# A six-layer decoder kernel: side steps split and retabulated, five evacuations moved to VectorE, filler matmuls ahead of twelve waits

## The chip, the cores and the metric

The kernel runs on one core of a Trainium2 chip. It has a matrix engine (TensorE, PE in the profile), whose weight loads are a row of their own (PEld), a vector engine (VectorE, DVE), an activation engine (ScalarE, ACT), a general engine (GpSimd, POOL) and SyncE (SP), which here issues all transfers. Each engine runs its own list of instructions in order; semaphores tie the lists together. The metric is the device time in microseconds (us), lower is better.

## What is computed

The input x is (2, 512, 128) in f32: batch B = 2, 512 tokens, width 128. Six layers are added to it one after the other, each on a layer norm of x:

```python
x = x + _L0_attn_ref(_layernorm(x), ...)      # self-attention, one head of 128
x = x + _L0_xattn_ref(_layernorm(x), ctx, mask, ...)   # cross-attention, 16 heads of 8, 77 keys
x = x + _L0_ffn_ref(_layernorm(x), ...)       # 8 experts, the best 2 of each token count
x = x + _L1_attn_ref(_layernorm(x), ...)      # retention, 16 heads of 8, gated
x = x + _L1_xattn_ref(_layernorm(x), ctx, ctx, _lenS2, ...)  # attention, 77 past + 512 new keys
x = x + _L1_ffn_ref(_layernorm(x), ...)       # 512 hidden units with a sine of theta + 0.1 h
```

The text calls them layers 0 to 5. In layer 4 every one of the 16 heads has scores of 512 by 589, a softmax over them and a product with the values. In layer 3 the scores are weighted by a decay, divided by the clipped sum of their absolute values, and each head's output is normalised.

## The kernel before

The kernel writes each engine's list by hand. The two halves of the batch, b = 0 and b = 1, are two streams of work. For each layer `begin(l, b)` holds the norm and the projections, `bulk(l, b)` the long part (attention, experts, retention, heads) and `end(l, b)` the output projection and the residual. These are generators, and a `yield` ends one step. `weave` joins them: while the bulk of one batch half runs as the main stream, the `end` and `begin` steps of the other half are put between its steps as side steps. `merge` does this with a table of `ORDER`: entry 0 says how many side steps go ahead of the main stream, entry k + 1 how many go behind its step k. There is a table for each engine and each stretch: "rise" (layers 0 to 2, where batch 1 follows batch 0), (2, 1), (3, 0), (3, 1), (4, 0), (4, 1) named after the bulk that is the main stream, and "close". A table says only in which order an engine meets its work. When the work runs is set by the semaphores.

All matmuls write PSUM tiles. There are four banks `one0` to `one3` and two double banks `pair0` and `pair1`. `claim(pe, key, ring)` takes the next bank of a ring for the tile `key`, and makes PE wait until whoever read the bank's last tile has drained it. The reader waits on `filled`, and increments `drained`. Most tiles are copied out by `evac` on ACT (line 1419), some on DVE.

The pieces that the text speaks of:

- The norm. DVE makes statistics (`statistics`, lines 976 and 979), POOL makes veps = variance + eps (line 1675) and rstd = veps to the power of -1/2 (line 1676), DVE makes xn (line 986), PE transposes it (tile `xT`, line 452), ACT copies it to xnT, and the projections read xnT (line 457 and 462).
- Layer 0's attention (`self_attention` on PE): four score tiles, then four transposed tiles of probabilities (`pT`), then all of P.V into the tile `o`.
- Layer 1 needs the context's keys and values; their projections and the small DVE operations on them (lines 1064, 1000, 1068) are `context()`, a part of batch 1's stream.
- Retention (layer 3): per head n of 32, a diagonal tile `dg` (line 839; DVE multiplies it by a triangle at line 1318 and ACT takes the absolute value at line 1634) and a tile `of` in a double bank with the blocks off the diagonal (lines 843 to 845). `of` goes to one of four buffers Aoff with its absolute value: even n on ACT (line 1639), odd n on DVE (line 1325). The fourth buffer lies in the tensor `params`, and so is printed as params. `far_sums` (line 856) and `near_sums` (lines 869, 872) sum them up in the tile `nt`.
- Heads (layer 4): for eight groups j of four heads, ten score tiles of 128x1024 go through Exp on ACT (line 1436) and into the tile `ov` (line 558). The maxima are made ahead of time: PE makes score tiles (lines 528 and 530), DVE reduces them (line 1026, tensors Mn and Mp). Finished `ov` tiles are copied to PT by ACT.
- Behind the heads: `oT` is transposed (line 919), DVE divides by the sums (lines 1349, 1350), PE transposes once more into `onT` (line 926) and projects (line 462); then follow the residual (line 994), the last norm and the feed-forward layer: tiles f1 (line 457), a range reduction and a product with the sine on DVE (`wrap`, `mix`), Sin and Relu on ACT, and y (line 738).

## Time and profile before

| | us |
|---|---|
| median of three runs | 448.06 |
| lowest and highest | 446.47, 448.44 |
| the profiled execution | 451.48 |
| its span, from the first to the last instruction | 449.6 |
| mean granted clock of PE in it | 0.958 |

### The profile page before, as it was taken

How to read it: one execution, taken by the hardware profiler on the slowest of the kernel's cores; microseconds unless marked ns; L12 is line 12 of the kernel's file. 1: busy time of each engine (PE TensorE's matmuls, PEld its weight loads, DVE VectorE, ACT ScalarE, POOL GpSimd, SP SyncE). 2: the span in 40 equal slices, each digit the busy share in tenths (PEclk: the TensorE clock that was granted, in tenths of full speed). 3: DMA queues.
4: the chain of work that ended last, by engine and by line, in shares of the span. 5: the costliest groups of instructions: out<-in, count | busy, mean ns of one | idle time of the engine just before them, and what ended most of it. 6: DMA issues, size and time to landing. Idle time of an engine off the chain costs nothing.

```text
span 449.6 us, 7342 instructions
## 1 busy us (share of the span) xinstructions
PE 386.7 (86%) x2796; PEld 207.8 (46%) x2796; DVE 287.1 (64%) x684; ACT 237.6 (53%) x360; POOL 42.0 (9%) x51
## 2 busy tenths in 40 slices
PE   2958878698999899979987888779999999999666
PEld 2544634343678567856664345323323233422335
DVE  4442644663247655497569477898689999815745
ACT  2513463347332425274855642656675666698745
POOL 4921002100001100010002000110000000100020
PEclk9995996869999999999998999999999999999969
DMA  7800000000000000120100000000000000000001
GB/s 241 339 0 16 2 0 0 0 1 0 2 1 0 14 1 1 45 87 2 37 15 2 15 23 15 0 1 2 23 1 12 13 1 1 0 1 1 2 0 47
DMA packets 9127, 10.85 MB, mean 24 GB/s; under 512 B 3819, under 2 KB 8069, under 8 KB 8709
## 3 DMA queue, kind: packets, MB, share of 16 engines
q1 hardware_dynamic: 9093, 10.39, 7.1%
q8 instruction: 22, 0.36, 0.3%
q14 instruction: 12, 0.10, 0.1%
HBM read 7.45 MB, written 0.52 MB: 18 GB/s over the span
## 4 chain that ended last, share of the span: by engine, by line
PE 66%; DVE 17%; ACT 9%; issue 4%; DMA 1%; POOL 1%; SPq 0%; DVEq 0%; ACTq 0%; POOLq 0%
PE one L558 7%; PE one L786 6%; PE pair L539 6%; DVE Mn L1026 5%; PE one L457 4%; PE one L530 4%; PE pair L800 3%; PE one L800 3%; PE one L462 2%; PE one L856 2%; PE one L473 2%; PE one L528 2%; PE one L452 2%; PE pair L462 2%; PE pair L601 2%
## 5 line engine op out<-in xcount | busy, mean ns | idle before, releaser
L1436 ACT ACTIVATE big<-pair 128x1024 f32<-128x1024 f32 (+1 forms) x80 | 79.4, 1023 | 35.6 <-PE pair L539 35.0
L1026 DVE TENSOR_REDUCE Mn<-one 128x1 f32<-128x512 f32 x128 | 80.6, 681 | 11.5 <-PE one L530 11.3
L530 PE MATMUL one<-kw,qst 128*128 128x512 f16 x128 | 42.7, 383 | 7.4 <-DVE Mn L1026 6.5
L558 PE MATMUL one<-big,vst 128*32 128x512 f32 (+1 forms) x320 | 42.6, 605 | 1.4 <-ACT PT L1419 1.3
L539 PE MATMUL pair<-qst,kw 128*128 128x512 f16 x128 | 37.5, 380 | 0.7 <-DVE qst L1038 0.6
L786 PEld LDWEIGHTS one<-params,big 128*128 128x128 f32 x256 | 30.8, 192 | 3.6 <-issue 2.9
L1634 ACT ACTIVATE big<-big 128x512 f32<-128x512 f32 x32 | 19.9, 630 | 22.3 <-DVE big L1318 22.3
L786 PE MATMUL one<-params,big 128*128 128x128 f32 x256 | 31.0, 275 | 0.0
L1675 POOL TENSOR_SCALAR veps<-mv 128x4 f32<-128x4 f32 x12 | 3.2, 263 | 271.2 <-DVE mv L979 271.2
L530 PEld LDWEIGHTS one<-kw,qst 128*128 128x128 f16 x128 | 12.3, 97 | 34.9 <-DVE Mn L1026 21.1
L1318 DVE TENSOR_TENSOR big<-one,params 128x512 f32<-128x512 f32 x32 | 21.5, 683 | 10.4 <-PE one L839 10.1
L1459 ACT ACTIVATE big<-pair 77x512 f32<-77x512 f32 x32 | 18.1, 590 | 14.7 <-PE pair L601 14.5
L452 PE MATMUL one<-params,xn 128*128 128x128 f32 x48 | 10.3, 348 | 18.1 <-DVE xn L986 10.0
L1303 DVE TENSOR_TENSOR big<-one,big 128x512 f32<-128x512 f32 x24 | 15.4, 684 | 16.1 <-PE one L819 16.1
L457 PE MATMUL one<-xnT,params 128*128 128x512 f32 x38 | 22.5, 718 | 1.9 <-ACT xnT L1419 1.8
L1618 ACT ACTIVATE big<-pair,params 128x512 f32<-128x512 f32 x17 | 11.4, 683 | 22.1 <-DVE big L1303 22.1
L1419 ACT ACTIVATE xnT<-one 128x512 f32<-128x512 f32 x12 | 7.1, 595 | 28.8 <-PE one L452 28.8
L528 PE MATMUL one<-kbd,qst 128*128 128x308 f16 x55 | 16.7, 313 | 4.1 <-DVE Mx L1026 2.9
L528 PEld LDWEIGHTS one<-kbd,qst 128*128 128x128 f16 x55 | 5.4, 99 | 31.2 <-DVE Mn L1026 14.1
L539 PEld LDWEIGHTS pair<-qst,kw 128*128 128x128 f16 x128 | 11.5, 98 | 16.7 <-ACT big L1436 5.2
L986 DVE TENSOR_SCALAR xn<-X,mv,rstd 128x128 f32<-128x128 f32 x48 | 13.4, 341 | 7.6 <-POOL rstd L1676 7.5
L473 PE MATMUL one<-hi,halves 128*128 128x512 f16 (+1 forms) x37 | 14.2, 396 | 4.4 <-DVE lo L1000 3.7
(296 smaller groups left out, 771.1 us busy)
## 6 DMA issues: line engine op xcount, KB each, us to landing
kw<-kst SPq DMA_DIRECT2D x64, 32.0 KB, 1.9
params<-par_dram SPq DMA_DIRECT2D x1, 1408.0 KB, 13.8
params<-par_dram SPq DMA_DIRECT2D x1, 1116.0 KB, 9.2
params<-par_dram SPq DMA_DIRECT2D x1, 1024.0 KB, 11.0
params<-par_dram SPq DMA_DIRECT2D x1, 904.0 KB, 4.6
halves<-half_dram SPq DMA_DIRECT2D x1, 800.0 KB, 7.8
params<-par_dram SPq DMA_DIRECT2D x1, 526.0 KB, 14.4
X<-x_dram SPq DMA_DIRECT2D x2, 256.0 KB, 3.0
```

The costliest lines, as they stand in the source:

```text
L457: pe.matmul(t.ap[:, 0:n], w, xnT[:, b] if rhs is None else rhs, start=True, stop=True).then_inc(t.filled, 1)
L473: pe.matmul(o, half_of(names[0])[:, s * 128:(s + 1) * 128], hi[:, b, which, src], start=True, stop=False)
L528: pe.matmul(t.ap[:, 0:G * KC], q, kbd[:, b, s], start=True, stop=True).then_inc(t.filled, 1)
L530: pe.matmul(t.ap, q, kw[:, j % KR, g], start=True, stop=True).then_inc(t.filled, 1)
L539: mm = pe.matmul(t.wide[0:nk, i], keys, qst[:, b, s], start=True, stop=True)
L558: mm = pe.matmul(t.ap[32 * g:32 * g + 32], window(vst[0:nk, b, k], 4 * g + s), big[0:nk, 2 * buf + g % 2], start=first, stop=last)
L786: mm = pe.matmul(y.ap[:, c * 128:(c + 1) * 128], big[:, buf, c * 128:(c + 1) * 128], par_of("c_w2")[:, (2 * e + hf) * 128:(2 * e + hf + 1) ...
L800: pe.matmul(t.ap, w, xnT[:, b], start=True, stop=True).then_inc(t.filled, 1)
L1026: v.tensor_reduce(dst, src, AX.X, ALU.max).then_inc(t.drained, 1)
L1318: v.tensor_tensor(big[:, n % 8].rearrange("p (c q) -> p c q", c=NC), t.ap.rearrange("p (c q) -> p c q", c=NC), par_of("d_tri").unsqueeze(1 ...
L1436: a.activation(big[0:nk, 2 * buf:2 * buf + 2], t.wide[0:nk], ACT.Exp, scale=SCALE).then_inc(t.drained, 1)
L1634: a.activation(big[:, 8 + n % 8], big[:, n % 8], ACT.Abs).then_inc(absd_ready, 1)
```

## The change

Six things change.

1. `claim` puts matmuls without use behind the bank's wait and ahead of the first real one: `AWAKE` names twelve tiles and how many, 61 in all. Each multiplies 128 columns of the constant f16 tile `still` (all ones, a memset on DVE) with its 512 columns into the bank just claimed; the real matmul overwrites it. The 22 at ("xT", 0, 0), the first tile of the kernel, stand ahead of the wait for the first parameters.
2. Five evacuations go from ACT to DVE: the `ov` tiles of groups 5, 6 and 7, xT of (5, 0) and onT of (4, 0).
3. Of the 32 Aoff evacuations in retention DVE keeps n = 3, 7, ..., 31; the other eight that it had go to ACT.
4. veps goes from POOL to DVE, behind a wait on the aggregate.
5. Layer 0's P.V is made by `attend` block by block, each block one step behind the transposes of the next.
6. Side steps with two or more operations on DVE and ACT are split by more `yield`s, and all tables of `ORDER` are new.

```diff
     ("pe", "rise"): (
...
-    ("pe", 3, 1): (0, 0, 0, 0, 2, 1, 1, 4, 1, 1, 6, 4, 0, 2, 2, 2, 2),
...
+    ("pe", 3, 1): (0, 0, 0, 0, 1, 1, 0, 0, 0, 0, 0, 1, 19, 1, 2, 0, 3),
...
+AWAKE = {
+    ("mT", "b", 5): 1, ("nq", 1, 0): 3, ("onT", "e", 1): 3, ("ov", "b", 3): 1, ("ov", "b", 7): 1, ("stk",
+    "d", 1, 0): 2, ("xT", 0, 0): 22, ("xT", 1, 1): 2, ("xT", 2, 1): 1, ("xT", 3, 1): 3, ("xT", 5, 1): 19,
+    ("y", 5, 0): 3
 }
...
@@ -251,6 +257,8 @@
...
+            for _ in range(AWAKE.get(key, 0)):
+                pe.matmul(t.ap, still[:, 0:128], still[:, :], start=True, stop=True)
             return t
...
@@ -359,6 +368,8 @@
...
+        OFF_ON_DVE = range(3, 2 * H, 4)
+        OV_ON_DVE = (5, 6, 7)
...
@@ -445,8 +456,10 @@
...
+                    pe.wait_ge(still_ready, 1)
+                t = claim(pe, ("xT", l, b), ring[b])
+                if l == 0 and b == 0:
                     pe.wait_ge(par_in[0], 16)
-                t = claim(pe, ("xT", l, b), ring[b])
...
@@ -757,16 +770,23 @@
...
-                    yield
-                ready(("v", 0, b))
-                t = claim(pe, ("o", 0, b), ring[b])
-                for c in range(NC):
-                    ready(("pT", b, c))
-                    for k in range(NC):
-                        mm = pe.matmul(t.ap[:, c * 128:(c + 1) * 128], PT[:, b * NC + c, k * 128:(k + 1) * 128],
-                                       vtok[:, b, k], start=(k == 0), stop=(k == NC - 1))
-                mm.then_inc(t.filled, 1)
-                yield
+                    if c:
+                        attend(b, c - 1)
+                    yield
+                attend(b, NC - 1)
+                yield
+
+            def attend(b, c):
+                if c == 0:
+                    ready(("v", 0, b))
+                    claim(pe, ("o", 0, b), ring[b])
+                t = tiles[("o", 0, b)]
+                ready(("pT", b, c))
+                for k in range(NC):
+                    mm = pe.matmul(t.ap[:, c * 128:(c + 1) * 128], PT[:, b * NC + c, k * 128:(k + 1) * 128],
+                                   vtok[:, b, k], start=(k == 0), stop=(k == NC - 1))
+                if c == NC - 1:
+                    mm.then_inc(t.filled, 1)
...
@@ -968,6 +988,7 @@
...
+            v.memset(still[:, :], 1.0).then_inc(still_ready, 1)
...
@@ -977,7 +998,8 @@
...
-                ins.then_inc(stats_ready[b], 1)
+                link(ins)
+                v.tensor_scalar(veps[:, b], mv[:, b, :, 1], LN_EPS, None, ALU.add).then_inc(stats_ready[b], 1)
...
@@ -1039,6 +1061,8 @@
...
+                    if n == 2 and j - 1 in OV_ON_DVE:
+                        values_copy(j - 1)
...
@@ -1050,6 +1074,12 @@
...
+                if b == B - 1 and B * SL - 1 in OV_ON_DVE:
+                    values_copy(B * SL - 1)
+
+            def values_copy(j):
+                t = full(("ov", "e", j))
+                v.tensor_copy(oT[:, j // SL, j % SL], t.ap).then_inc(t.drained, 1)
...
@@ -1067,11 +1097,11 @@
...
-                yield
+                    yield
                 for b in range(B):
                     dve.wait_ge(kadd_ready[b], 1)
                     context_rows("b", b)
-                yield
+                    yield
...
@@ -1120,6 +1150,9 @@
...
+                if (l, b) == (5, 0):
+                    t = full(("xT", l, b))
+                    v.tensor_copy(xnT[:, b], t.ap).then_inc(t.drained, 1)
...
@@ -1179,13 +1212,13 @@
...
+                    yield
                     for which in range(2):
                         dve.wait_ge(hi_ready[b], 4 + which)
                         dve.wait_ge(rot_ready, 2 * b + which + 1)
                         v.tensor_tensor(lo[:, b, which, 0:S], rot[:, b, which], hi[:, b, which, 0:S],
                                         ALU.subtract).then_inc(lo_ready[b], 1)
-                    yield
-                    yield
+                        yield
...
@@ -1208,7 +1241,8 @@
...
-                    for _ in range(6):
+                        yield
+                    for _ in range(5):
                         yield
...
@@ -1317,7 +1351,7 @@
...
-                    if n % 2:
+                    if n in OFF_ON_DVE:
                         t = full(("of", j, g))
...
@@ -1352,6 +1386,9 @@
...
+                    if (l, b) == (4, 0):
+                        t = full(("onT", tag, b))
+                        v.tensor_copy(onT[:, b], t.ap).then_inc(t.drained, 1)
...
@@ -1436,7 +1473,7 @@
...
-                    if n == 2 and j >= 1:
+                    if n == 2 and j >= 1 and j - 1 not in OV_ON_DVE:
                         evac(("ov", "e", j - 1), oT[:, (j - 1) // SL, (j - 1) % SL])
...
@@ -1444,8 +1481,6 @@
...
-                if b == B - 1:
-                    evac(("ov", "e", B * SL - 1), oT[:, B - 1, SL - 1])
...
@@ -1482,7 +1517,8 @@
...
-                evac(("xT", l, b), xnT[:, b])
+                if (l, b) != (5, 0):
+                    evac(("xT", l, b), xnT[:, b])
...
@@ -1504,21 +1540,22 @@
...
+                    yield
                     t = full(("gate", b))
                     a.activation(th[b].rearrange("p c d -> p (c d)"), t.ap, ACT.Tanh, scale=0.5).then_inc(th_ready, 1)
+                    yield
...
                         a.activation(hi[:, b, which, 0:S], rot[:, b, which], ACT.Identity).then_inc(hi_ready[b], 1)
-                    yield
+                        yield
...
+                    yield
                     for s in range(SL):
                         evac(("stk", "d", b, s), kst[:, b, s])
-                        if s % 2:
-                            yield
+                        yield
...
@@ -1527,16 +1564,15 @@
...
                     high(("kT", l, b), b, hi[:, b, 1, 0:S], tiles[("kT", l, b)].ap, 0.0)
+                    yield
                     high(("qT", l, b), b, hi[:, b, 0, 0:S], tiles[("qT", l, b)].ap, 0.0)
                     yield
                     for s in range(SL):
                         evac(("stk", "e", b, s), kst[:, b, s], bias=par_of("kconst"))
-                        if s % 2:
-                            yield
+                        yield
...
@@ -1632,7 +1669,7 @@
...
-                    if n % 2 == 0:
+                    if n not in OFF_ON_DVE:
...
@@ -1650,7 +1687,7 @@
...
-                    if l in (1, 4) and n == 2:
+                    if l in (1, 4) and n == 2 and (l, b) != (4, 0):
                         evac(("onT", "b" if l == 1 else "e", b), onT[:, b])
...
@@ -1672,7 +1709,6 @@
...
-                link(p.tensor_scalar(veps[:, b], mv[:, b, :, 1], LN_EPS, None, ALU.add))
                 p.tensor_tensor(rstd[:, b], veps[:, b], neghalf[:, 0:NC], ALU.pow).then_inc(rstd_ready[b], 1)
...
```

What the new tables do is shown at three places. The first is DVE between layer 0's output and layer 1's projections of batch 0. Before:

```order
L994 TENSOR_TENSOR X<-one1,R 128x512
L1064 TENSOR_SCALAR kadd<-mask_u,params 128x77
L1000 SCALAR_TENSOR_TENSOR lo<-one3,params,hi 128x77
L1068 TENSOR_TENSOR vst<-pair1,params 77x16x8
L1064 TENSOR_SCALAR kadd<-mask_u,params 128x77
L1000 SCALAR_TENSOR_TENSOR lo<-pair1,params,hi 128x77
L1068 TENSOR_TENSOR vst<-pair0,params 77x16x8
L976 BN_STATS bn<-X 128x6 x4
L979 BN_AGGR mv<-bn 128x2 x4
L986 TENSOR_SCALAR xn<-X,mv,rstd 128x128 x4
```

And now:

```order
L1016 TENSOR_TENSOR X<-one1,R 128x512
L997 BN_STATS bn<-X 128x6 x4
L1000 BN_AGGR mv<-bn 128x2 x4
L1002 TENSOR_SCALAR veps<-mv 128x4
L1008 TENSOR_SCALAR xn<-X,mv,rstd 128x128 x4
L1094 TENSOR_SCALAR kadd<-mask_u,params 128x77
L1022 SCALAR_TENSOR_TENSOR lo<-one3,params,hi 128x77
L1098 TENSOR_TENSOR vst<-pair1,params 77x16x8
L1094 TENSOR_SCALAR kadd<-mask_u,params 128x77
L1022 SCALAR_TENSOR_TENSOR lo<-pair1,params,hi 128x77
L1098 TENSOR_TENSOR vst<-pair0,params 77x16x8
```

The six operations kadd, lo and vst, twice each, stood ahead of the statistics and now stand behind xn.

The second is DVE at the beginning of retention, batch 0 (`big<-one` is the triangle product of a head, `Aoff<-pair` and `params<-pair` the evacuations of `of`). Before:

```order
L1318 TENSOR_TENSOR big<-one0,params 128x512
L1318 TENSOR_TENSOR big<-one1,params 128x512
L1325 TENSOR_SCALAR Aoff1<-pair1 128x768
L1318 TENSOR_TENSOR big<-one2,params 128x512
L1318 TENSOR_TENSOR big<-one0,params 128x512
L1325 TENSOR_SCALAR params<-pair1 128x768
L976 BN_STATS bn<-X 128x6 x4
L979 BN_AGGR mv<-bn 128x2 x4
L1318 TENSOR_TENSOR big<-one1,params 128x512
L1318 TENSOR_TENSOR big<-one2,params 128x512
```

And now:

```order
L1352 TENSOR_TENSOR big<-one0,params 128x512
L1352 TENSOR_TENSOR big<-one1,params 128x512
L1352 TENSOR_TENSOR big<-one2,params 128x512
L997 BN_STATS bn<-X 128x6 x4
L1000 BN_AGGR mv<-bn 128x2 x4
L1002 TENSOR_SCALAR veps<-mv 128x4
L1352 TENSOR_TENSOR big<-one0,params 128x512
L1359 TENSOR_SCALAR params<-pair1 128x768
L1352 TENSOR_TENSOR big<-one1,params 128x512
L1352 TENSOR_TENSOR big<-one2,params 128x512
```

Two evacuations in four heads became one, the statistics of batch 1 go one head earlier, and veps is new.

The third is PE from onT of layer 4, batch 1, to the end (the rows are onT, y of (4, 1), xT of (5, 1), the four f1 tiles, and y of (5, 0) and (5, 1)). Before:

```order
L926 MATMUL pair0<-params,Osb 128x128 x4
L462 MATMUL pair1<-params,qT 128x128 x4
L452 MATMUL one0<-params,xn 128x128 x4
L457 MATMUL one1<-xnT,params 128x512
L457 MATMUL one2<-xnT,params 128x512
L457 MATMUL one3<-xnT,params 128x512
L457 MATMUL pair0<-xnT,params 128x512
L738 MATMUL one2<-params,PT 128x128 x16
L738 MATMUL pair1<-params,PT 128x128 x16
```

And now:

```order
L261 MATMUL pair0<-still 128x512 x3
L946 MATMUL pair0<-params,Osb 128x128 x4
L475 MATMUL pair1<-params,qT 128x128 x4
L261 MATMUL one0<-still 128x512 x19
L465 MATMUL one0<-params,xn 128x128 x4
L470 MATMUL one1<-xnT,params 128x512
L470 MATMUL one2<-xnT,params 128x512
L470 MATMUL one3<-xnT,params 128x512
L470 MATMUL pair0<-xnT,params 128x512
L261 MATMUL one2<-still 128x512 x3
L751 MATMUL one2<-params,PT 128x128 x16
L751 MATMUL pair1<-params,PT 128x128 x16
```

The filler matmuls (`still`) stand ahead of three tiles, the 19 ahead of the transposes of xn.

## Rows read from the trace of the kernel before

**Rows 1.** The page, part 1: busy time, share of the span, instructions.
```profile
PE 386.7 (86%) x2796; PEld 207.8 (46%) x2796; DVE 287.1 (64%) x684; ACT 237.6 (53%) x360; POOL 42.0 (9%) x51
```

**Rows 2.** Busy time by stage: stretch, its length, busy of each engine, granted clock.
```profile
97.00:190.00 93.00, 89.51 (x537) 60.56 (x536) 47.20 (x130) 39.24 (x71) 3.31 (x6) 1.00 0.03 7
190.00:282.00 92.00, 79.21 (x1070) 48.38 (x1069) 66.10 (x132) 51.55 (x87) 5.90 (x9) 0.98 0.08 24
282.00:310.00 28.00, 22.55 (x121) 7.87 (x119) 26.57 (x67) 17.17 (x18) 3.83 (x5) 1.00 0.00 1
310.00:395.00 85.00, 83.31 (x482) 28.99 (x480) 73.67 (x152) 56.14 (x66) 1.27 (x2) 1.00 0.03 7
395.00:419.00 24.00, 23.09 (x137) 6.53 (x132) 10.18 (x19) 20.14 (x23) 1.09 (x1) 1.00 0.00 0
```

**Rows 3.** Timeline of the start: start, length, engine, line, tiles, count, [wait].
```profile
8.11 1.97 PE L452 MATMUL one<-params,xn 128*128 128x128 f32 x8 [8.11 <-DMA params<-par_dram]
...
9.91 3.28 PE L457 MATMUL one<-xnT,params 128*128 128x512 f32 x4
...
14.96 1.88 PE L457 MATMUL pair<-xnT,params 128*128 128x512 f32 x4
```

**Rows 4.** Timeline from layer 0 to layer 1 of batch 0.
```profile
29.22 0.31 DVE L1064 TENSOR_SCALAR kadd<-mask_u,params 128x77 f32<-128x77 uint8 x1
...
30.48 0.86 DVE L976 BATCH_NORM_STATS2 bn<-X 128x6 f32<-128x128 f32 x4
...
33.79 1.16 PE L452 MATMUL one<-params,xn 128*128 128x128 f32 x4 [5.22 <-DVE xn L986]
...
39.81 0.63 PE L474 MATMUL one<-lo,halves 128*128 128x512 f16 x1
...
40.23 0.63 PE L473 MATMUL one<-hi,halves 128*128 128x512 f16 x1
```

**Rows 5.** Busy time of four stretches at the lower granted clock (columns of rows 2).
```profile
33.20:43.30 10.10, 7.94 (x31) 3.99 (x32) 2.82 (x7) 3.61 (x6) 1.33 (x2) 0.50 0.10 18
70.60:77.30 6.70, 5.91 (x27) 4.00 (x26) 3.04 (x12) 0.84 (x2) 1.26 (x1) 0.50 0.00 0
87.60:97.80 10.20, 8.99 (x35) 5.51 (x36) 6.44 (x25) 3.57 (x7) 0.00 (x0) 0.50 0.01 2
...
428.50:435.70 7.20, 4.59 (x8) 2.24 (x9) 1.64 (x6) 3.00 (x5) 2.48 (x2) 0.53 0.00 0
```

**Rows 6.** What PE waited for, 44 to 97: total, times, longest.
```profile
PE one L528 <- DVE Mx L1026: 2.9, 5, 0.9
PE one L473 <- DVE lo L1000: 1.6, 1, 1.6
```

**Rows 7.** Groups of 190 to 282: the far blocks' evacuations, DVE and ACT.
```profile
L1639 ACT ACTIVATE Aoff<-pair 128x768 f32<-128x768 f32 x16 | 12.8, 801 | 9.7 <-PE one L856 9.7
...
L1325 DVE TENSOR_SCALAR Aoff<-pair 128x768 int32<-128x768 int32 x8 | 7.6, 952 | 2.1 <-PE one L856 2.1
```

**Rows 8.** What PE waited for: 190 to 282, then 282 to 310.
```profile
PE pair L843 <- ACT Aoff L1639: 4.9, 5, 1.7
...
PE pair L843 <- DVE params L1325: 1.2, 1, 1.2
...
PE one L530 <- DVE Mn L1026: 4.4, 8, 1.7
```

**Rows 9.** Timeline of the tail, batch 1 from the last norm to the feed-forward.
```profile
427.80 0.64 POOL L1675 TENSOR_SCALAR veps<-mv 128x4 f32<-128x4 f32 x1 [31.26 <-DVE mv L979]
...
428.51 1.39 POOL L1676 TENSOR_TENSOR rstd<-veps,neghalf 128x4 f32<-128x4 f32 x1
...
430.43 1.16 PE L452 MATMUL one<-params,xn 128*128 128x128 f32 x4 [4.77 <-DVE xn L986]
...
432.27 4.58 PE L457 MATMUL one<-xnT,params 128*128 128x512 f32 x6 [0.69 <-ACT xnT L1419]
```

**Rows 10.** Line 1676 on POOL, all twelve: duration ns min/median/max.
```profile
L1676 POOL TENSOR_TENSOR rstd<-veps,neghalf x12: 1037/1037/1386, 5.4 to 428.5; 128x4 f32<-128x4 f32 x12
```

35 lines of the change are left out of this document (18 added, 17 removed), and 29 rows, old and new, of the table ORDER.

## The prediction

> **What bounds the kernel now.** I read the page's busy shares first: PE is busy for 386.7 of 449.6 us, DVE for 287.1, ACT for 237.6 [rows 1]. A share is a mean over unlike stages, so I read the busy time by stage next [rows 2]. From 97 to 190 us (experts), 310 to 395 and 395 to 419 (the cached heads) PE is busy for 89.5 of 93, 83.3 of 85 and 23.1 of 24 us: there nothing but less PE work helps. From 190 to 282 (retention, with the next layer's projections) PE is busy for 79.2 of 92, and the waits name who holds it up: evacuations of the off-diagonal scores into Aoff, 4.9 us on ACT and 1.2 us on DVE [rows 8]. From 282 to 310 DVE is busy for 26.6 of 28 us and PE waits 4.4 us for its maxima [rows 2, 8]. What is left are the places where every engine follows one chain: the start, the norm between layer 0 and layer 1, and the tail. Last I read the granted clock. In four long stretches it stands at 0.50, the 1.2 GHz level, and PE is busy for most of each [rows 5]. At the start the clock column reads 1.00, yet four passes of the 128x512 projection take 3.28 us at 9.91 and 1.88 us at 14.96 [rows 3]; so the first 5 us ran at the lower level too.
>
> **The start.** PE waits for the first parameters until 8.11 us [rows 3]. Now 22 matmuls on a constant tile (dummies, below) stand ahead of that wait. Their own wait is for a DVE memset at the head of DVE's list, which is over long before 8.11; I put their start at about 1.2 us, an estimate: the order has only that memset ahead of it. One f16 pass of 512 columns is 0.42 us at the low clock (40.23 less 39.81 [rows 4]), so half of it, 0.21, at 2.4 GHz. Before, PE matmuls ran slow from 8.11 to 13.2 and at full rate at 14.96 [rows 3]. If they are slow for 5.1 us here too, these are 12 of the 22, and 5.1 + 10 x 0.21 = 7.2 us end at 8.4. They overshoot the wait by 0.3. Gain: 3.28 - 1.88 = 1.4 on the four passes, and of the 1.97 us of transposes (half of it 1.0, but gated by xn) I take 0.4. Sum **-1.6** (bounds: 0, and -2.4). The interleaving of P.V with the transposes of P in layer 0 moves the same PE work in a stretch without long waits: 0.
>
> **Layer 0 to layer 1, batch 0.** Between the residual and the statistics DVE ran six small context operations, from 29.22 to 30.48: 1.26 us on the chain that PE waited 5.22 us for [rows 4]. They now stand behind xn. But their projections on PE now stand behind the transposes as well, and on ACT the two `hi` evacuations of the context stay ahead of xnT; so xnT waits for two projections more, about 1.0 us. I take **-0.3** (bounds 0 and -1.26). In all twelve norms veps moves from POOL (0.23 us) to DVE behind a wait on DVE's own aggregate. It saves a queue's handling and adds a self-wait: 0 to -0.1 each, hidden or not; I take 0, with the DVE time (12 x 0.2 = 2.4 us) lying where DVE has slack except at 282 to 310.
>
> **The clock from 28 to 98 us.** Three stretches, 33.2 to 43.3, 70.6 to 77.3 and 87.6 to 97.8, have 7.9, 5.9 and 9.0 us of PE busy at 0.50 [rows 5]. Without the falls at most half of that, 11.4 us, could go; part of it is under waits for DVE and ACT. Five dummies stand in this region, by ones and twos, ahead of `ov`, `xT` and `mT` claims; each costs at most 0.21 (1.1 us in all) if its wait is too short. Before the first fall PE had waited 5.22 us; this wait shrinks to about 4, and what follows is as thin as before, so I expect that fall again. For the other two I take a fifth of their 7.4 us: **-1.5** (bounds +1.1 and -7.4).
>
> First the row, then the rule. From 44 to 97 us the longest wait of PE was 1.6 us [rows 6], so at 70.6 and 87.6 the clock fell in a merely thin stretch. The Trainium skill, "TensorE: Matmul & The Clock Gate", section "HAM oscillation — how this bites in real kernels", lays the fall to an idle gap between matmul bursts that is long enough. By that rule single dummies ahead of short waits buy nothing and this term is 0; by the row it can be up to -7.4. It is a rival below.
>
> **Experts, 97 to 190.** PE idles for 3.5 us [rows 2]. Finer side steps can close some: **-0.3** (0 to -2).
>
> **Retention and first heads, 190 to 310.** Before, DVE took every second Aoff evacuation, 16 x 0.95 = 15.2 us; now every fourth, 8. ACT gets eight more at 0.80 [rows 7]. DVE: 66.1 - 7.6 = 58.5 of 92; ACT: 51.6 + 6.4 = 58.0. The load is even, and neither is the bound by its sum. PE's idle time over the two stages is 12.8 + 5.4 = 18.2 us [rows 2]; the gain can't exceed it, and eight evacuations off DVE are worth at most 7.6. DVE is the late engine from 282, and the 19 side steps that PE now runs in a row in batch 1's retention hand DVE its first maxima in one piece ahead of that stretch. Against it: five of six Aoff waits of PE were on ACT already. I take somewhat under half of 7.6, **-3.5** (bounds +9.6, below, and -7.6). Six dummies and more (`xT` of 3,1, `stk`, `nq`) add at most 8 x 0.21 = 1.7, inside these bounds.
>
> **Heads, 310 to 419.** PE is the bound; three ov evacuations, one onT and one xnT leave ACT for DVE, which has 10.2 of 24 us busy in the last stage while ACT has 20.1 [rows 2]. Only small waits of PE can go: **-0.6** (+0.5 to -1.5).
>
> **The tail.** Behind the last residual two feed-forward operations on DVE ran beside POOL, where veps took 0.64 us and rstd 1.39 [rows 9], against a median of 1.04 for rstd [rows 10]. All four now stand ahead of the residual, and veps is on DVE: -0.7. For that the first of them stands ahead of the head division and delays the residual by about 0.3. PE waits 4.77 us for xn; 19 dummies at 0.21 are 4.0 us, just inside, and PE goes on at 2.4 GHz: the transposes lose 0.4 of 1.16, and two passes for the first f1 tile 0.8 of 1.7 (six passes took 4.58 [rows 9]); then ACT has its next tile at once, -0.3. Of three dummies ahead of y of batch 0 the wait for a PSUM bank covers most. Sum -0.7 + 0.3 - 0.4 - 0.8 - 0.3 = **-1.9** (bounds +0.5 and -3).
>
> **Sum.** -1.6 - 0.3 - 1.5 - 0.3 - 3.5 - 0.6 - 1.9 = -9.7. The profiled execution took 451.48 us (span 449.6 and 1.9 around it) and lies 3.4 above the median of 448.06; I take the terms from its rows and the sum off the median: **438.4 us**. Its own range is 434.5 to 442.
>
> **Rivals.** *Only the ends pay.* Start and tail are single chains; in the middle one wait is traded for another: -3.5, so 444.6. For it: PE is at 96 to 98% in three stages. Against it: 18.2 us of idle PE in the other two. *The short dummies change nothing.* The clock falls at 70.6 and 87.6 as before, since a matmul of 0.2 us ahead of a short wait leaves the stretch as thin: 438.4 + 1.5 = 439.9. The Trainium skill's rule above would have it so. *The clock holds from 28 to 98.* The first fall goes (3.2 of its 4.0) and 5.0 instead of 1.5 from the others: 438.4 - 3.2 - 3.5 = 431.7. *ACT becomes what PE waits for in retention (slower).* Five waits for ACT's Aoff cost 4.9 us, 1.0 each, the longest 1.7 [rows 8]. If each of the eight moved evacuations makes a wait of 1.2 us, that is +9.6 instead of -3.5: 451.5. It turns the whole change into a loss from 6.2 / 8 = 0.8 us each. Against it: ACT had 40 us free in that stage. *The constant tile doesn't lift the clock.* 22 x 0.42 = 9.2 us from 1.2 end at 10.4 (+2.3), and 19 x 0.42 = 8.0 overrun the tail's 4.77 by 3.2: 438.4 + 1.6 + 2.3 + 1.9 + 3.2 = 447.4, no change. It decides at 0.31 us for each at the start.
>
> **How the numbers follow.** Likeliest case 0.48; ends only 0.18; short dummies without effect 0.12; clock holds 0.11; ACT late 0.07; no lift 0.04. About 0.5% (2.2 us) is what a measurement can tell from no change. Faster: 0.48 + 0.12 + 0.11 and most of 0.18 (a quarter of it could end above 445.8): 0.85. Same 0.08, slower 0.07. The range for 8 in 10 goes from 431.7 less a little, 431.5, to 445.8: it leaves out ACT late, no lift, the upper edge of "ends only" and the lower one of "clock holds", some 0.18.
>
> **What would show it.** Start: the four passes after the transposes take 1.9 us, not 3.3. Retention: PE's waits for Aoff under 4 us in all and those for maxima from 282 on near 2; over 8 us for Aoff on ACT means the slow rival. Clock: stretches at 0.50 between 28 and 98 us add up to 27.0 us before; near 20 is my case, under 10 the optimistic one. Tail: rstd at 1.04 us, the clock at 1.00 from 430 on, and 2 us less from the last residual of layer 4 to the end. Wrong would make it above all a middle that only shifts its waits, and a wait shorter than the dummies that stand in it.

## The result, and the profile of the changed kernel

The changed kernel takes **444.43 us** (median of 14 executions, 443.19 to 446.82). Beside it the kernel before ran eleven times more, and all 14 of its executions now give 450.81 us (446.47 to 454.76), 2.75 above the three that the forecast started from. The ratio is 0.9893 (95% interval 0.9871 to 0.9916): faster by 1.1% (1.4% by the medians), where 2.15% had been forecast. The profiled executions stand 7.05 us apart (451.48 and 444.43; spans 449.6 and 442.6).

All ratios here leave out the executions more than 1.5% above the fastest of their kernel and the medians don't, so the two can differ by up to a per cent.

The first reading is TensorE's granted clock. These are the busy times of stretches of the changed kernel (stretch, length, busy time and instructions of PE, PEld, DVE, ACT and POOL, clock, DMA share, GB/s): its low stretches, all of 28 to 98 us, and the tail.

```profile
29.80:36.60 6.80, 5.40 (x30) 3.81 (x30) 3.00 (x11) 1.14 (x3) 2.15 (x2) 0.52 0.02 4
87.70:91.10 3.40, 3.40 (x6) 1.56 (x6) 2.08 (x10) 0.89 (x2) 0.00 (x0) 0.52 0.00 0
289.20:292.70 3.50, 3.34 (x13) 0.76 (x14) 2.35 (x6) 0.32 (x1) 0.00 (x0) 0.55 0.01 2
421.00:436.00 15.00, 14.31 (x80) 9.11 (x79) 9.32 (x26) 9.03 (x17) 2.10 (x2) 1.00 0.00 1
28.00:98.00 70.00, 53.95 (x302) 28.82 (x303) 37.95 (x123) 32.18 (x61) 5.59 (x5) 0.93 0.02 3
```

The same 70 us of the kernel before:

```profile
28.00:98.00 70.00, 51.85 (x262) 28.87 (x261) 35.81 (x115) 27.00 (x50) 6.33 (x8) 0.80 0.02 3
```

The kernel before has 27 us of these 70 at the lower level (10.1, 6.7 and 10.2 [rows 5]), the changed kernel 10 (a clock of 0.93 over 70 us). The falls at 70.6 and 428.5 [rows 5] are gone, and so is a shorter one at 241 us that [rows 5] leave out (its row stands in the section on the forecast); those at 33.2 and 87.6 are shorter, and there is a new one at 289 us. Over the span the clock went from 0.958 to 0.985.

Next the stages, each moved by the 7 us that the changed kernel is ahead when it gets there (columns as above):

```profile
183.00:275.00 92.00, 79.41 (x1070) 47.43 (x1067) 59.35 (x124) 56.28 (x94) 5.36 (x7) 1.00 0.08 23
275.00:303.00 28.00, 21.82 (x112) 7.62 (x116) 24.99 (x64) 15.95 (x17) 3.58 (x4) 0.94 0.00 1
303.00:388.00 85.00, 83.27 (x479) 29.52 (x479) 74.03 (x146) 55.18 (x65) 1.02 (x1) 1.00 0.03 7
388.00:412.00 24.00, 23.93 (x138) 6.76 (x136) 15.12 (x35) 19.38 (x21) 1.09 (x1) 1.00 0.00 1
```

Against [rows 2], VectorE has 6.8 us less in the retention stage (59.35 after 66.10) and ScalarE 4.7 more, as the change says. TensorE's busy time there is the same, filler passes included, and its waits are no shorter: 6.8 us for Aoff where it was 4.9 + 1.2, all of it for ScalarE now, and 4.9 us for maxima where it was 4.4. The waits of TensorE in 183 to 275 and in 275 to 303 us (total, times, longest), against [rows 8]:

```profile
PE pair L863 <- ACT Aoff L1676: 6.8, 9, 1.4
...
PE one L543 <- DVE Mn L1048: 4.9, 7, 1.8
```

Start and tail in the timeline of the changed kernel (start, length, engine, line, tiles, [wait]), against [rows 3] and [rows 9]:

```profile
1.45 6.98 PE L261 MATMUL one<-still 128*128 128x512 f16 x22 [1.45 <-DVE still L991]
8.28 1.04 PE L465 MATMUL one<-params,xn 128*128 128x128 f32 x8
9.57 1.98 PE L470 MATMUL one<-xnT,params 128*128 128x512 f32 x4 [0.25 <-ACT xnT L1456]
...
31.20 1.16 PE L465 MATMUL one<-params,xn 128*128 128x128 f32 x4 [3.94 <-DVE xn L1008]
...
421.13 4.26 PE L261 MATMUL one<-still 128*128 128x512 f16 x19
423.37 0.17 DVE L1002 TENSOR_SCALAR veps<-mv 128x4 f32<-128x4 f32 x1
423.62 1.02 POOL L1712 TENSOR_TENSOR rstd<-veps,neghalf 128x4 f32<-128x4 f32 x1 [31.31 <-DVE veps L1002]
...
425.23 0.95 PE L465 MATMUL one<-params,xn 128*128 128x128 f32 x4
...
426.87 2.84 PE L470 MATMUL one<-xnT,params 128*128 128x512 f32 x6 [0.69 <-ACT xnT L1456]
```

The four passes at the start take 1.98 instead of 3.28 us; the six at the end 2.84 instead of 4.58; rstd is back at 1.02 from 1.39; and the wait for layer 1's first tile is 3.94 instead of 5.22.

To divide the 7 us I compared when the same instruction starts in both traces, and took the difference of each piece between two such landmarks:

| piece, by its last landmark | before | after | difference | forecast |
|---|---|---|---|---|
| start, to the first projection of layer 0's output | 27.41 | 26.10 | -1.31 | -1.6 |
| to layer 1's first transposes | 6.38 | 5.10 | -1.28 | -0.3 |
| to the first expert pass | 63.05 | 57.06 | -5.99 | -1.5 |
| to the first diagonal score (experts) | 93.08 | 94.61 | +1.53 | -0.3 |
| to the 13th score tile of layer 4 (retention, first heads) | 118.53 | 121.61 | +3.08 | -3.5 |
| to the end of the last values (heads) | 111.16 | 110.54 | -0.62 | -0.6 |
| to TensorE's end (tail) | 26.16 | 24.09 | -2.07 | -1.9 |

The fifth piece ends where the forecast's own stretch of 190 to 310 us ends, at a score tile with the same passes around it in both traces (before, then changed):

```profile
308.45 0.59 PE L539 MATMUL pair<-qst,kw 128*128 128x512 f16 x2
```

```profile
304.49 0.59 PE L552 MATMUL pair<-qst,kw 128*128 128x512 f16 x2
```

Between the first diagonal score and this tile TensorE has the same matmuls in both kernels, and eight filler passes more in the changed one. So the ends and the heads did what was forecast, the stretch of the clock did four times as much, and experts, retention and first heads gave 4.6 us back.

### The profile page after: what moved, and what is told of

It reads as the page before. It is cut to its first block, busy times and chain, and to the rows that moved or that the text cites. A ratio compares the mean times of both kernels' runs of the same rounds, so it can differ in the third digit from the quotient of the medians.

```text
span 442.6 us, 7460 instructions
## 1 busy us (share of the span) xinstructions
PE 392.3 (89%) x2857; PEld 207.8 (47%) x2857; DVE 285.5 (65%) x694; ACT 240.0 (54%) x363; POOL 38.2 (9%) x39
## 4 chain that ended last, share of the span: by engine, by line
PE 66%; DVE 20%; ACT 8%; issue 4%; POOL 0%; DVEq 0%; ACTq 0%; POOLq 0%
PE one L571 8%; PE one L806 6%; PE pair L552 6%; DVE Mn L1048 5%; PE one L543 4%; PE one L470 4%; PE one L261 3%; PE pair L820 3%; PE one L475 2%; PE one L820 2%; PE one L876 2%; PE one L541 2%; PE one L786 2%; PE pair L475 2%; PE pair L614 2%
## 5 line engine op out<-in xcount | busy, mean ns | idle before, releaser
L571 PE MATMUL one<-big,vst 128*32 128x512 f32 (+1 forms) x320 | 43.5, 616 | 1.2 <-ACT big L1473 0.6
L1712 POOL TENSOR_TENSOR rstd<-veps,neghalf 128x4 f32<-128x4 f32 x12 | 12.2, 1018 | 260.5 <-DVE veps L1002 260.5
L1337 DVE TENSOR_TENSOR big<-one,big 128x512 f32<-128x512 f32 x24 | 15.4, 684 | 18.7 <-PE one L839 18.7
L1494 ACT ACTIVATE big<-pair 77x512 f32<-77x512 f32 x32 | 18.1, 590 | 12.3 <-PE pair L614 12.3
L1676 ACT ACTIVATE Aoff<-pair 128x768 f32<-128x768 f32 x24 | 19.3, 806 | 9.9 <-PE one L876 9.9
L470 PE MATMUL one<-xnT,params 128*128 128x512 f32 x38 | 19.7, 634 | 1.8 <-ACT xnT L1456 1.6
L820 PE MATMUL pair<-xnT,params 128*128 128x512 f32 x34 | 18.0, 626 | 0.0
L486 PE MATMUL one<-hi,halves 128*128 128x512 f16 (+1 forms) x37 | 13.3, 370 | 4.9 <-DVE lo L1022 3.7
```

Of the source, the lines that this page charges most:

```text
L470: pe.matmul(t.ap[:, 0:n], w, xnT[:, b] if rhs is None else rhs, start=True, stop=True).then_inc(t.filled, 1)
L571: mm = pe.matmul(t.ap[32 * g:32 * g + 32], window(vst[0:nk, b, k], 4 * g + s), big[0:nk, 2 * buf + g % 2], start=first, stop=last)
L820: pe.matmul(t.ap, w, xnT[:, b], start=True, stop=True).then_inc(t.filled, 1)
L1676: a.activation(Aoff[n % 4], t.wide.rearrange("p a q -> p (a q)")[:, 0:768], ACT.Abs).then_inc(t.drained, 1)
```

## The experiments

All kernels below ran beside the kernel before on the same chip. There were three chips, and the median of the kernel before was 450.45 to 451.33 us, so medians of two kernels from different chips can differ by up to 0.9 us for that alone. The filler passes are in two kinds: the two **long groups** (22 at the start, 19 at the end) and ten **short groups** of one to three passes (20 in all).

**1. The change without its passes.**

```diff
-AWAKE = {("mT", "b", 5): 1, ... ("xT", 0, 0): 22, ... ("xT", 5, 1): 19, ("y", 5, 0): 3}
+AWAKE = {}
```

This kernel and the next three were built on the theory that the passes are the whole gain (theory A) against the rival that the new order is (theory B).

> The changed kernel with AWAKE emptied: its order, evacuations and veps are as in the change, only the 61 filler matmuls are gone. Theory A (the clock is most of the gain: the fillers at both ends give about 3.5 us and the short ones the 17 us less of low clock between 28 and 98 us, some 4 to 5 us): this kernel takes about as long as the kernel before, 448 to 450 us, ratio to it near 1.00, and the clock stands at 0.50 for 25 us or more between 28 and 98 us again. Rival B (the new order of layers 0 to 2 made that stretch shorter and denser by itself): only the ends come back, 3.5 us, so 447 to 448 us, and low clock between 28 and 98 us stays near 10 us.

Measured: 450.77 us (449.02 to 451.77), ratio 1.0019 (0.9991 to 1.0047). All that the change does beside the passes is worth nothing without them. The low clock in 28 to 98 us is 20 us in its trace, between what the two theories wanted. Its 28 to 98 us and its tail:

```profile
28.00:98.00 70.00, 53.03 (x281) 29.92 (x281) 37.53 (x122) 27.60 (x53) 5.59 (x5) 0.85 0.02 3
425.00:438.00 13.00, 7.83 (x20) 4.16 (x21) 6.27 (x20) 5.75 (x11) 2.11 (x2) 0.61 0.00 1
```

It isn't idle work, though. This kernel reaches the first diagonal score at 187.40 us, 2.5 ahead of the kernel before (189.92), and loses it again: its retention takes 86.81 us from the first to the last diagonal score, with a fall of the clock at 263, where the kernel before takes 83.70.

**2. The long groups alone, on the kernel before.**

```diff
+AWAKE = {("xT", 0, 0): 22, ("xT", 5, 1): 19}
```

> The kernel before with the 22 filler matmuls ahead of the first parameters and the 19 ahead of the last norm's transposes, and nothing else. If the two ends are worth what the two traces show (1.5 us up to the first output projection, about 1.0 us of the tail, the other 1 us of which comes from the order of the feed-forward steps): 2.5 us less than the kernel before, ratio 0.994. If the ends' gain is taken back in the middle (same order, later clock falls): ratio above 0.998.

Measured: 447.73 us (443.29 to 451.21), ratio 0.9942 (0.990 to 0.9983). The profiled execution, at 443.29 the fastest of the twelve, shows 28 to 98 us at a clock of 0.93, although no instruction between the two groups had changed:

```profile
28.00:98.00 70.00, 52.38 (x299) 27.25 (x299) 36.87 (x118) 32.55 (x61) 6.32 (x8) 0.93 0.02 3
```

**3 and 4. One half of the new order taken back.** The change, with passes, but the order, tables and evacuations of layers 2 to 5 as before (3), or those up to layer 1 as before (4).

```diff
-    ("pe", 3, 1): (0, 0, 0, 0, 1, 1, 0, 0, 0, 0, 0, 1, 19, 1, 2, 0, 3),
...
-        OFF_ON_DVE = range(3, 2 * H, 4)
-        OV_ON_DVE = (5, 6, 7)
...
-    ("pe", "rise"): (
```

> The changed kernel with the part from layer 2 of batch 1 on as before: old tables for all stretches but the rise, no split steps there, every second Aoff evacuation on DVE, all five evacuations on ACT. Fillers, veps on DVE, and the new rise stay. Theory C (the new late part costs about 2.4 us between the end of the experts and the last ov, and gives 1 us back in the tail): 1 to 2 us faster than the changed kernel, 442.5 us, ratio 0.986. Rival D (the late part's loss in the one trace is the clock fall at 289 us, which comes and goes): within 0.5 us of the changed kernel, or slower by up to 3.5 us if the late part gives what was forecast.

> The changed kernel with the rise (layers 0 to 2) as before: old tables there, P.V in one block, context operations in one step; fillers, veps and the new late part stay. If the new rise order carries the 6 us that the traces show from 28 to 137 us: 447 to 449 us, ratio near 0.999 to 1.003. If the short fillers and the clock carry most of them: 444 to 446 us, ratio 0.991.

Measured: 445.84 us (ratio 0.9915, 0.9885 to 0.9946) and 444.37 (0.991, 0.9874 to 0.9947). By the medians neither half is worth more than 1.4 us. The theory that the late half costs time missed (442.5 expected); for the early half it was the outcome with the passes and the clock (444 to 446) that came. Both kernels keep the addition of epsilon on VectorE, which numbers 5 and 6 don't.

**5 and 6. All passes, and the short ones alone, on the kernel before.**

```diff
+AWAKE = {("mT", "b", 5): 1, ... ("xT", 0, 0): 22, ... ("xT", 5, 1): 19, ("y", 5, 0): 3}
```

> The kernel before with all 61 passes without use at their twelve waits, and nothing else: order, tables, splits and evacuations are those of before. Theory 'the passes are the whole gain': the time of the changed kernel, 443.5 to 445.5 us, ratio 0.985 to 0.991, low clock in the trace under 20 us of the span. Rival 'the new order carries part of it' (the split side steps shorten the waits in which the clock falls): 446.5 to 448.5, between the 447.73 of the two long groups alone and the changed kernel.

> The kernel before with the ten short groups of one to three passes (20 passes in all), and neither the 22 at the start nor the 19 at the end. Theory 'a few passes in a short wait keep the clock up between 36 and 98 us': about 3.3 us below before (what is left of 444.4 after the 447.7 of the long groups, from 450.4), so 446.5 to 448, the stretch at the end (428 to 436) at the low clock as before. Rival 'short groups change nothing, the long ones alone work and the rest is chance of a run': 450 to 451, ratio 0.998 to 1.002.

Measured: 448.72 us (446.41 to 451.59; ratio 0.9994, 0.9953 to 1.0036) and 453.08 (447.58 to 454.65; 1.0044, 0.9993 to 1.0095). Both expectations missed, number 5 by 0.2 us over its rival's range. On the old order the short groups are no gain: by the medians, each against the kernel before beside it, they cost 1.8 us alone and 0.2 on top of the long groups (-2.5 after -2.7). Yet in the trace of number 6 the low clock in 28 to 98 us is less than in the trace of before, with the short groups alone:

```profile
28.00:98.00 70.00, 52.43 (x289) 27.62 (x288) 37.87 (x121) 31.22 (x59) 6.33 (x8) 0.90 0.02 3
```
Theory A was too simple as well: the passes need some part of the rest.

**7. The long groups alone, on the changed kernel.**

```diff
-    ("mT", "b", 5): 1, ("nq", 1, 0): 3, ("onT", "e", 1): 3, ("ov", "b", 3): 1, ("ov", "b", 7): 1,
...
+    ("xT", 0, 0): 22, ("xT", 5, 1): 19
```

> The changed kernel with the long groups alone (22 at the start, 19 at the end); its ten short groups are left out. If the short groups are what the first runs leave for them: 3 us above the changed kernel, 446.5 to 448, its clock between 0.960 and 0.975, and a wide spread of its runs as in the kernel before with the long groups alone (443.3 to 450.1). Rival, short groups change nothing on the new order: 444 to 445.5 and a spread of 3 us.

Measured: 445.11 us (443.65 to 448.64), ratio 0.991 (0.9867 to 0.9953). The ten short groups are worth 0.7 us by the medians, less than these runs can tell from none. They do narrow the spread (444.43 with them lies between 443.2 and 446.8).

**8. A filled wait more.** The changed kernel with 14 passes ahead of layer 1's first transposes, where TensorE waits 3.94 us.

```diff
+    ("xT", 1, 0): 14,
```

> The changed kernel with 14 passes more, at the wait of 3.94 us for layer 1's first normalized tile (27 to 31 us), behind which the clock is low from 29.8 to 36.4 in every trace so far. 14 passes of some 0.22 us are 3.0 us, so they end before the tile is there. Theory 'what falls behind an idle TensorE is kept by work without use': no low clock between 29 and 37, mean clock 0.992, and since TensorE is what is waited for in most of 31 to 37, 1.5 to 3 us off the changed kernel: 441.5 to 443. Rival 'the wait is VectorE's, and TensorE has slack behind it': the clock holds and the time stays within 0.7 us of 444.4. Rival 'the passes come late': 445 to 446.

Measured: 445.01 us (441.49 to 445.84, 6 executions), ratio 0.9897 (0.9838 to 0.9957). The profiled execution took 441.49 and shows what was meant, a wait of 0.83 (timeline) and no fall at all from 28 to 98 us (busy times):

```profile
27.23 3.19 PE L257 MATMUL one<-still 128*128 128x512 f16 x14
31.25 1.10 PE L461 MATMUL one<-params,xn 128*128 128x128 f32 x4 [0.83 <-DVE xn L1004]
```

```profile
28.00:98.00 70.00, 55.50 (x326) 28.15 (x324) 39.29 (x127) 34.31 (x65) 5.59 (x5) 1.00 0.02 3
```

The other five executions had clocks of 0.981 to 0.985 and took 443.1 to 445.8. In all six traces with these 14 passes the fall at 29 us is gone, and layer 1's first values start 24.8 us after its transposes instead of 25.3 to 26.3 in the other traces of the new early order. The median didn't follow.

**9. The split of the off-diagonal evacuations taken back.**

```diff
-        OFF_ON_DVE = range(3, 2 * H, 4)
+        OFF_ON_DVE = range(1, 2 * H, 2)
```

> The changed kernel with the evacuations of the off-diagonal scores shared as before, every second one on VectorE (16 and 16) instead of every fourth (8 and 24). My forecast's term 'eight evacuations off VectorE are worth somewhat under half of 7.6 us' gives the changed kernel plus 3.5, 447.5 to 448.5. Theory from the traces: between the first and the last diagonal score the changed kernel needs 84.55 us where the kernel before needs 83.70 with a clock fall inside it, because TensorE waits for either engine's evacuation alike (6.1 us before, 5.7 after); then the time stays within 0.7 us of the changed kernel or gets up to 1 us better, 443.5 to 445, with waits for ACT's Aoff back near 5 and for VectorE's near 1.

Measured: 449.11 us (447.05 to 450.29), ratio 0.9984 (0.9947 to 1.0021): 4.7 us over the changed kernel. The theory made from the two traces is wrong here, and the number of my forecast is the better one. Its retention takes 88.67 us instead of 84.55, all of it in the second half. About 1 us of it comes with a fall behind a wait for ScalarE's evacuation (timeline row, then the stretch behind it):

```profile
242.10 0.34 PE L863 MATMUL pair<-qst,kw 128*128 128x384 f16 x1 [1.69 <-ACT Aoff L1676]
```

```profile
243.20:247.00 3.80, 3.42 (x30) 1.47 (x30) 2.97 (x11) 1.57 (x3) 1.01 (x1) 0.55 0.00 0
```

The other 3 us come ahead of the last two heads, with a wait for VectorE's maxima and a second fall, where the changed kernel has no wait over 1 us:

```profile
268.83 0.99 PE L543 MATMUL one<-kw,qst 128*128 128x512 f16 x3 [1.74 <-DVE Mn L1048]
```

```profile
270.60:274.00 3.40, 3.40 (x43) 2.45 (x44) 1.89 (x3) 1.33 (x2) 0.00 (x0) 0.51 0.00 0
```

**10. The kernel before with all passes and one edit more, epsilon added on VectorE.**

```diff
-                ins.then_inc(stats_ready[b], 1)
+                link(ins)
+                v.tensor_scalar(veps[:, b], mv[:, b, :, 1], LN_EPS, None, ALU.add).then_inc(stats_ready[b], 1)
...
-                link(p.tensor_scalar(veps[:, b], mv[:, b, :, 1], LN_EPS, None, ALU.add))
```

> The kernel before with all 61 passes and one edit of the change more: the addition of epsilon ahead of the power is on VectorE, not on GpSimd. With the passes alone the old order took 448.7. From the traces: layer 0 to layer 1 takes 6.38 us in every trace with the addition on GpSimd and 5.10 with it on VectorE (1.28 less), and the tail from the last normalized tiles to the end 14.98 against 13.9 (1.1 less). Theory 'this one edit is what the passes need': 446.0 to 447.0, about half of what parts 448.7 from 444.4; the rest is in the retention (86.19 against 84.55). Rival, an order effect that no part has alone: 448 to 449.

Measured: 446.39 us (444.45 to 449.61), ratio 0.9922 (0.9882 to 0.9961), as expected: 2.3 us under the same kernel without the edit. Its timeline shows a part of the gap that is left. TensorE stands still for 3.02 us at 236.5 to 239.5, because VectorE runs a layer norm's statistics ahead of the evacuation that TensorE needs, and behind it the clock is low (TensorE's row, VectorE's, and the busy times of the stretch):

```profile
239.47 0.34 PE L853 MATMUL pair<-qst,kw 128*128 128x384 f16 x1 [3.02 <-DVE params L1337]
```

```profile
236.45 0.87 DVE L987 BATCH_NORM_STATS2 bn<-X 128x6 f32<-128x128 f32 x4
237.36 0.38 DVE L990 BATCH_NORM_AGGREGATE mv<-bn 128x2 f32<-128x6 f32 x4
...
238.46 0.95 DVE L1337 TENSOR_SCALAR params<-pair 128x768 int32<-128x768 int32 x1
```

```profile
240.20:247.00 6.80, 6.11 (x32) 2.38 (x24) 3.08 (x5) 2.64 (x4) 1.09 (x1) 0.55 0.00 0
```

**11. The same kernel with the new split, in the old order.**

```diff
-                    if n % 2:
+                    if n % 4 == 3:
...
-                    if n % 2 == 0:
+                    if n % 4 != 3:
```

> The kernel before with all passes and the addition of epsilon on VectorE (446.39), and now every fourth instead of every second off-diagonal evacuation on VectorE, in the order before. Undone in the changed kernel this split cost 4.7 us (449.11 against 444.43), with waits of TensorE for ACT's Aoff of 5.7 us in seven; in the old order there is a wait of 3.02 us for VectorE's evacuation at 240 us, behind which the clock is low until 248. Theory 'the split takes that wait away whatever the order': 442.5 to 444.5 and no low clock from 240 to 248. Rival 'split and tables only fit together': 446 to 449, with new waits for ScalarE. If the rival holds, my forecast's term of -3.5 for the retention was the worth of the split against a table made for it, not against the kernel before.

Measured: 444.50 us (442.38 to 445.74, 6 executions), ratio 0.9877 (0.9828 to 0.9926). The trace has a shorter wait, and the fall behind it is gone:

```profile
240.78 0.34 PE L853 MATMUL pair<-qst,kw 128*128 128x384 f16 x1 [1.68 <-DVE params L1337]
```

```profile
240.20:247.00 6.80, 4.71 (x36) 2.07 (x37) 3.54 (x9) 3.83 (x7) 1.32 (x2) 1.00 0.00 0
```

The two traces differ by 0.7 us in the retention (87.26 and 86.53), the medians by 1.9, and the two intervals overlap. This kernel has the tables and side steps of before, the passes, and two small edits, and it is as fast as the whole change (444.43).

**12 and 13. Old order from layer 2 on, 14 passes at layer 1's first tile.** Number 12 keeps the five short groups before 98 us (the second line below), number 13 has none.

```diff
-    ("nq", 1, 0): 3, ("onT", "e", 1): 3, ("stk", "d", 1, 0): 2, ("xT", 3, 1): 3, ("y", 5, 0): 3
-    ("mT", "b", 5): 1, ("ov", "b", 3): 1, ("ov", "b", 7): 1, ("xT", 1, 1): 2, ("xT", 2, 1): 1
+    ("xT", 1, 0): 14
...
-        OFF_ON_DVE = range(3, 2 * H, 4)
```

> The new order up to layer 1 and the addition on VectorE, the order before from layer 2 on; passes without use at the start (22), at the wait for layer 1's first tile (14), at five short waits before 98 us (6 in all) and at the end (19), none in retention and close. The traces give by segments: start to first diagonal score 180.1 (as with the 14 passes), to the last one 83.7 instead of 84.55 to 86.6, heads 133.0, close 2.8 instead of 3.7, tail 14.0: together 2 to 3 us under the changed kernel, 441 to 442.5. Rival 'the passes in retention hold the clock there': a fall at 230 to 250 costs as much as their absence saves, 443.5 to 445.

> As the kernel with the order before from layer 2 on, but with passes at three waits only: start (22), layer 1's first tile (14), end (19); none at the short waits. If the short groups before 98 us hold the clock, this loses 1 to 3 us against the kernel that has them (443 to 445) and its clock is lower by 0.01; if not, it is equal or 0.5 us better, since six passes of 0.21 us go.

Measured: 444.14 us (ratio 0.9866, 0.9813 to 0.9919) and 444.01 (0.9882, 0.9825 to 0.9938), six executions each. Six short passes change nothing that can be measured here. Both traces have the wait of 3.02 us at 240 and the fall behind it, so the retention took 86.5 and 86.2 us, not the 83.7 that I expected from the trace of before.

**14 and 15. Passes only where a wait is left, and two places more in the first heads.** The changed kernel with the 14 passes and without the groups at nq, onT and y; then with 5 and 4 passes ahead of two score tiles, before waits of 1.80 and 1.52 us for VectorE's maxima.

```diff
-    ("nq", 1, 0): 3, ("onT", "e", 1): 3, ("y", 5, 0): 3
+    ("xT", 1, 0): 14
...
+    ("sc", "e", 0, 1, 0): 5, ("sc", "e", 0, 2, 1): 4
```

> The changed kernel with 14 passes at the wait for layer 1's first tile, and without those three short groups behind which TensorE had no wait left to fill (three each at nq of batch 1, onT of the last layer and y of layer 5). From the traces: the step from the first score tile to nq of batch 1 takes 1.52 us with its group and 0.87 without, the end from the last transposes 13.88 with and 13.26 without (0.65 and 0.62); the 14 passes give 2.8 us up to the first diagonal score in one trace (180.07 against 182.87). Theory 'each group is worth what the wait in it is': 441 to 443 us, 1.5 to 3 under the changed kernel. Rival 'the clock's falls are drawn anew with every edit': the same time as the changed kernel, 444 to 445, with falls at other places of the same sum.

> As the pruned kernel, with 5 and 4 passes more ahead of two score tiles of the first cached head (280 and 287 us), where TensorE waits 1.80 and 1.52 us for VectorE's maxima and the clock is low from 289 to 292.6. In the traces with that fall the heads take 134.24 us, in those without 133.0 to 133.3. Theory 'a filled wait keeps the clock': no fall between 286 and 298 and 0.5 to 1.2 us under the pruned kernel. Rival 'the passes delay the scores': equal or up to 1 us slower.

Measured: 444.32 us (ratio 0.9875, 0.9826 to 0.9925) and 444.03 (0.9867, 0.9823 to 0.9911). The nine passes did hold the clock from 275 to 300 us; first the trace without them (14), then with (15):

```profile
275.00:300.00 25.00, 18.93 (x112) 6.80 (x100) 21.13 (x56) 14.20 (x15) 2.49 (x3) 0.93 0.00 1
```

```profile
275.00:300.00 25.00, 20.65 (x149) 8.21 (x137) 21.74 (x58) 14.76 (x15) 2.49 (x3) 1.00 0.01 1
```

nq of batch 1 to the last score tiles went from 134.75 to 133.52 us. But this trace has a fall at 68 to 72 and one at 417 to 420 that the other lacks. Neither median can be told from the changed kernel's; both expectations were lower, by 1.3 us in number 14 and 0.2 in number 15.

**16 and 17. One long group at a time, on the changed kernel without the others.**

```diff
+AWAKE = {("xT", 0, 0): 22}
...
+AWAKE = {("xT", 5, 1): 19}
```

> The changed kernel with the 22 passes at the start as its only passes without use (450.77 with none, 445.11 with these and the 19 at the end). Direct worth: start to the first projection of batch 0, 20.10 us without and 17.8 with, so -2.3 us. Theory 'the start also moves what the clock does later' (in the old order the low clock between 28 and 98 us went from 27.0 to 10.2 us with the long groups alone): low clock in 28 to 98 us at 12 or less, against 20.4 without passes, and 446.5 to 448. Rival 'start and end pay only on the spot': 448 to 449.

> The changed kernel with the 19 passes at the end as its only passes without use. In the traces the part from the last transposes to the end takes 15.41 us without them and 13.26 with them: -2.2 us, so 448.3 to 449.2 from 450.77, if each group pays on the spot. Start-only and end-only gains then add up to at most the 5.7 us of both together; if they add to 4.5, the remaining 1.2 is the clock's falls elsewhere. Rival 'the end group is worth nothing alone': 450 to 451.

Measured: start only 445.30 us (444.18 to 449.71; ratio 0.9976, 0.9929 to 1.0022), end only 449.77 (448.12 to 453.13; 1.0025, 0.998 to 1.0069). The ratios don't separate either from the kernel before; against the 450.77 (449.02 to 451.77) of no passes, nine of the twelve with the start group lie between 444.18 and 446.38. On the spot the start group saves 1.4 us (the projection of layer 0's output starts at 26.81 instead of 28.24): 2.3 from the first transposes on, less 0.9 by which the group overran its wait in this trace; the median moved 5.5. The profiled one (449.2) was of the other three, so no trace shows where the nine had their falls. In its own trace the low clock from 28 to 98 us is 24 us, not 12 or less as the theory wanted. The end group gives 1.0, and does on the spot what it should: 13.9 us of tail instead of 15.4.

**18. The tables of the close as before, in the kernel of number 15.** VectorE's and ScalarE's tables of the close are put back too.

```diff
-    ("pe", "close"): (2, 0, 0, 0, 0, 0, 0, 2, 0, 0, 1, 0, 1, 7),
+    ("pe", "close"): (3, 0, 1, 0, 0, 0, 0, 1, 2, 1, 1, 0, 2, 1),
```

> The kernel with passes only at real waits and ahead of two score tiles of the first cached head (444.03), with the tables of the close (layer 5's last part) as before. In all traces with the new tables the last score tile's step to the end of the last values takes 3.70 us, with the old ones 2.78; the next steps are equal within 0.1. So 0.8 to 0.9 us less, 443.0 to 443.5. Rival: the new tables' evacuation on VectorE makes the 3.70, not the tables; then no difference.

Measured: 450.76 us (448.68 to 451.63), ratio 1.0055 (1.0013 to 1.0096). A miss, and clear, and its premise was a misread row. In the new steps the last two score tiles stand next to each other and the timeline prints them as one row, in the old ones a projection stands between them (changed, then before):

```profile
411.32 1.06 PE L552 MATMUL pair<-qst,kbd 128*77 128x512 f16 x4
```

```profile
415.52 0.62 PE L539 MATMUL pair<-qst,kbd 128*77 128x512 f16 x2
...
416.84 0.59 PE L539 MATMUL pair<-qst,kbd 128*77 128x512 f16 x2
```

So 3.70 us was counted from the last tile but one and 2.78 from the last. From the last tile but one it is 3.71 in the new steps and 4.09 in the old: nothing was late. The new time of 3.71 us is the same here, and the old tables don't fit the new steps. The tail's TensorE row:

```profile
434.76 6.97 PE L747 MATMUL pair<-params,PT 128*128 128x128 f32 x32 [2.92 <-ACT PT L1587]
```

It waits 2.92 us for ScalarE and then runs at the low clock; from the last transposes to the end it takes 18.95 us instead of 13.89.

The path from the kernel before to the changed one, by medians:

| kernel | us | mean clock, median of the executions |
|---|---|---|
| before | 450.5 to 451.3 | 0.958 |
| + long groups | 447.73 | 0.968 |
| + short groups too | 448.72 | 0.971 |
| + epsilon on VectorE | 446.39 | 0.980 |
| + a quarter of the evacuations on VectorE | 444.50 | 0.987 |
| the whole change | 444.43 | 0.984 |
| the whole change without passes | 450.77 | 0.954 |

Each single step is near the edge of what its intervals separate; the first to the last isn't. No kernel here beats the changed one by more than they can tell.

## Why the forecast was right in sign and wrong in size

**Start: right.** -1.3 (-1.5 from the first transposes) against -1.6, by the mechanism given: 22 passes from 1.45 to 8.43 us, an overshoot of 0.17 (8.28 against 8.11), and 1.3 off the four passes. What it left out is the group's effect beyond the spot (16).

**Layer 0 to layer 1: right, net.** The wait got 1.28 us shorter: 1.13 from the six context operations (6.23 us in the three traces that have veps on VectorE and the old early order, 5.10 in the new) and 0.15 from veps (6.38 to 6.23). The two projections that I charged against it came as well, one piece later: from the transposes to layer 1's first values the traces with a fall at 29 us take 24.5 to 24.9 us in the old early order, and those without the 14 passes 25.3 to 26.3 in the new. Together -1.28 and +0.4 to +1.8, near my -0.3.

**Clock from 28 to 98: the largest error of size.** -1.5 against about -6. I named near 20 us of low clock as my case and under 10 as the rival "clock holds"; it came to 10, the rival's side. The fault was to size it from the short groups that stand in this stretch alone, with no term for what a long group ahead of it does. By time, the start group alone brings nearly the whole gain on the new order (16), and the short groups none that can be measured (5 to 7, 12, 13). Which of them moves the falls is less plain, since a trace is one execution and the mean clock differs between executions of one kernel: over 28 to 98 us the clock is 0.93 with the long groups alone on the old order (2) and 0.90 with the short ones alone (6), but 0.85 with the long ones alone on the new order (7) and 0.83 with the start group alone (16). So the rival "short dummies change nothing" was right on the worth of the dummies and wrong on the time, since it took them for the only cause. That a fall needs no long wait did hold, as [rows 6] had it: in the ten us ahead of the changed kernel's fall at 87.7 us TensorE's longest wait is 0.78. The Trainium skill, "TensorE: Matmul & The Clock Gate", section "HAM oscillation — how this bites in real kernels", lays a fall to a long idle gap, which this isn't; the section after it, "A second HAM failure mode: psum-queue depth-cycling", has one case of frequent short idle times, and this stretch looks like that.

**Retention and first heads: the step that failed.** -3.5 against +3.08. The forecast took under half of the 7.6 us that leave VectorE, as if TensorE had waited for that work. Its own signs say that it didn't come: waits for Aoff under 4 us and for maxima near 2 were wanted, and 6.8 and 4.9 came. Two things were wrong with it. First, the term was taken against one wait of 1.2 us for VectorE [rows 8]; that wait was short where TensorE itself was slow just ahead of it. It is 1.23 in the two traces with a fall ahead of it (before and 2), and 2.79 to 3.02 in the six of the old late order without one (3, 5, 6, 10, 12, 13). No run changes the clock there alone, so this is read from traces and not tested. The split shortens the wait (11). In the old order its worth is 1.9 by medians whose intervals overlap; in the new order undoing it costs 4.7, clear of the intervals, though there behind other waits (9). So the split is worth its place with the clock up, and is no gain over the kernel before, whose retention takes 83.7 us where number 11's takes 86.5. The stretch just ahead of the wait, in the kernel before:

```profile
241.00:245.00 4.00, 4.00 (x70) 2.76 (x59) 3.86 (x10) 2.40 (x5) 0.54 (x2) 0.57 0.01 4
```

Second, what the change adds. The short groups at xT, stk and nq are 1.25 us (from the first diagonal score to nq of batch 1 the changed kernel takes 94.21 us, start only 92.96); my bound for them, "at most 1.7, inside these bounds", was nearly their price. A new fall at 289 us behind waits of 1.80 and 1.52 for maxima is 1.2 (15). That leaves 0.6 us that no run explains, and the fall at 241 us went without a gain.

**Experts: a small term of the wrong sign.** -0.3 against +1.5. Of this 0.7 stands ahead of the experts' first product (17.4 to 18.1 us), 0.6 between it and the end of the first batch half's sums, 0.3 behind them; that wasn't tried apart.

**Heads: right.** -0.62 against -0.6. The piece takes 111.2 us in every trace of the old late order and 110.5 in every one of the new.

**Tail: right.** -2.07 against -1.9, with rstd at 1.02, the clock at 1.00 and the six passes at 2.84 as named.

**The base.** The sum was taken off 448.06, the median of three, though the profiled execution stood at 451.48. Fourteen executions put the median at 450.81. Off that, -9.7 gives 441.1; the terms themselves missed by 2.7 us (-9.7 against the two traces' -7.05), the base by as much again. The rival "only the ends pay" (444.6) came nearest in time, and that was luck. The ends' own pieces are -3.4, as it said; but between them stand another -3.3 net that it put at nothing, and its base was 2.75 too low.

What stays open: why a group at the start raises the mean clock by far more than its own stretch (0.954 to 0.973 in the median execution of number 1 and 16), and why each kernel has its own few mean clocks. The runs show that it is so and don't explain it.

## What to carry to other kernels

Read a trace's waits together with the granted clock under them: an engine that runs at half rate hides how late its partners are, so cover that is cheap to remove at the low clock becomes a wait once the clock is up, and the worth of edits doesn't add (by the medians passes alone -2.5, the rest alone 0, both -6.4; by the ratios 0.9994, 1.0019 and 0.9893). Put passes without use into one long wait of TensorE, the start above all, before sprinkling them over short ones, where they cost 0.21 us each and gained nothing that could be measured. And never take the median of three as the base when the profiled execution itself stands 3 us off it. When you time a piece, count the same instructions in both traces, and end the piece where the forecast's term ends: two neighbouring tiles that the timeline merges into one row were read here as a delay of 0.9 us.

## What the runs showed of the hardware

The same program's executions differ by their mean clock, and the records of unprofiled ones show nothing else. Of 29 executions of the kernel before on one chip, eight with a mean clock of 0.973 or 0.977 took 445.1 to 446.5 us, ten with 0.956 or 0.958 took 450.2 to 451.8, and ten with 0.947 or 0.951 took 452.6 to 453.8. Between 0.977 and 0.958 lie 17 us at half rate (2 x 0.019 x 450) and 5.3 us of time (451.0 less 445.7, the medians), so 0.3 us for each us at the low level. The changed kernel's trace has 24.5 us less of it (37.8 at 0.958, 13.3 at 0.985): 7.4 by that price, as much as the whole difference of the two traces. So with no edit at all the kernel before comes within 0.6 to 2.1 us of the changed kernel's median in eight of 29 executions; by that price most of what the change gains is that its 14 executions all have a mean clock of 0.973 or more.

The column reads 1.00 from the start on, yet of the 22 passes at 1.45 us the whole group takes 6.98 us, 0.32 each, where 14 at 27 us take 3.19, 0.23 each. The first microseconds are slow whatever the column says, and the same group took from 6.29 to 7.86 us in other traces.
